# Zero products behind the first eight steps of TensorE in a gated cross-attention kernel

## What was changed

A function `keep_clock(n)` issues two products of the zero tile (512 columns each) into the path bank of batch 2, which no step has used by then. It is called behind each of PE's first eight steps. It waits for nothing and signals nothing; the order of the other steps stays.

```diff
+            def keep_clock(n):
+
+                for _ in range(2):
+                    mm(bank(2), zeros[:, 0:P], zeros[:], start=True, stop=True)
+
...
             warm_up()
             project_k(0)
+            keep_clock(0)
             rows_T(0, 0)
+            keep_clock(1)
             project_k(1)
+            keep_clock(2)
             project_q(0)
+            keep_clock(3)
             lora_1()
+            keep_clock(4)
             rows_T(0, 1)
+            keep_clock(5)
             scores0(0, 0)
+            keep_clock(6)
             lora_2()
+            keep_clock(7)
             project_v(0)
             scores0(1, 0)
             project_q(1)
```

## What the kernel has to compute

```python
x = x + jnp.tanh(g_xattn[0]) * _L0_xattn_ref(_layernorm(x), ctx_768, Wq, Wk, Wv, Wo, bo)    # 4 heads
x = x + jnp.tanh(g_ffn[0]) * _L0_ffn_ref(_layernorm(x), W, b, lora_down, lora_up, down_aux, up_aux)
x = x + jnp.tanh(g_xattn[1]) * _L1_xattn_ref(_layernorm(x), ctx_768, ctx_768, Wq, bq, Wk, bk, Wv, bv)
x = x + jnp.tanh(g_ffn[1]) * _L1_ffn_ref(_layernorm(x), W_qkv, b_qkv, W_gate, b_gate, W_experts, b_experts)

# _L0_xattn_ref, where the change acts
qp = q @ Wq.T
kp = kv @ Wk.T
vp = kv @ Wv.T
scores = jnp.einsum('bhqd,bhkd->bhqk', qh, kh) * scale
# _L0_ffn_ref: the low-rank weight
lilora_weight = up_aux @ (lora_up @ (lora_down @ down_aux))
```

## Where the time went without the edit

| what | value |
|---|---|
| profiled execution, its own time | 134.2 us |
| span of its slowest core (core 2) | 132.3 us |
| spans of the eight cores | 128.9 to 132.3 us |
| busy share: PE, DVE, POOL, ACT | 91%, 72%, 68%, 66% |
| PE's share of the chain of waits that ended last | 55% |
| idle time of PE ahead of `project_k(0)`, core 2 | 1.66 us |
| idle time of PE ahead of the first mx transpose (21.36 us), core 2 | 0.41 us |

### One profiled run, no edit

How to read it: one execution, slowest core, us unless ns; L and a number is a source line. 1 busy time by engine, 2 the same in 40 slices (tenths; PEclk the granted TensorE clock), 3 DMA queues, 4 the chain that set the end, 5 groups by cost and what they waited for, 6 DMA issues and landing times.

```text
span 132.3 us, 3914 instructions; the slowest of 8 cores (128.9 to 132.3 us)
## 1 busy us (share of the span) xinstructions
PE 120.6 (91%) x1485; PEld 91.1 (69%) x1485; DVE 95.8 (72%) x219; ACT 87.2 (66%) x185; POOL 89.8 (68%) x137
## 2 busy tenths in 40 slices
PE   6958998999998999799997999999999999999980
PEld 2223565978776779688986888887866866768860
DVE  0086689985599465489876989889966977396861
ACT  3138667697536887566277777568588988398920
POOL 8756278069998799986472752965166389679491
PEclk9985599999999999999999999999999998999999
DMA  3888999446000393000530065000000000001111
GB/s 71 201 248 269 288 278 299 171 116 248 2 0 5 28 306 149 0 5 0 128 115 0 0 132 230 0 7 0 0 0 5 2 2 0 5 0 40 35 39 36
DMA packets 6454, 11.44 MB, mean 86 GB/s; under 512 B 1036, under 2 KB 2468, under 8 KB 6436
## 3 DMA queue, kind: packets, MB, share of 16 engines
q1 hardware_dynamic: 6436, 11.20, 29.1%
HBM read 10.74 MB, written 0.46 MB: 85 GB/s over the span
## 4 chain that ended last, share of the span: by engine, by line
PE 55%; DVE 10%; POOL 9%; ACT 9%; issue 7%; DMA 5%; SPq 2%; POOLq 1%; DVEq 0%; ACTq 0%
PE path_ps L385 21%; PE quad L385 18%; DMA ctf<-in_ctx_T 5%; PE quad L639 4%; PE quad L447 4%; DVE mx L1220 4%; POOL ln_rs L1503 2%; PE quad L620 2%; POOL xres L1585 2%; PE path_ps L468 2%; POOL p_lo L1514 2%; POOL ln_sh L1506 1%; ACT xn L878 1%; PE quad L515 1%; PE quad L644 1%
## 5 line engine op out<-in xcount | busy, mean ns | idle before, releaser
L1585 POOL TENSOR_TENSOR xres<-xres,lin 112x256 f32<-112x256 f32 x32 | 27.2, 854 | 8.9 <-ACT lin L974 7.4
L974 ACT ACTIVATE lin<-quad,cgS 112x256 f32<-112x256 f32 x32 | 13.4, 472 | 6.2 <-PE quad L385 6.0
L1514 POOL TENSOR_TENSOR p_lo<-pT,p_hi 125x896 f16<-125x896 f32 (+1 forms) x8 | 11.6, 1466 | 4.2 <-ACT p_hi L906 4.2
L878 ACT ACTIVATE xn<-xres,ln_sh,ln_rs 112x255 f32<-112x255 f32 (+1 forms) x16 | 9.6, 598 | 6.1 <-POOL ln_sh L1506 5.8
L385 PE MATMUL quad<-wexs_hi,xT_hi 128*112 128x512 f16 x32 | 12.6, 393 | 0.0
L385 PE MATMUL quad<-wexs_hi,xT_lo 128*112 128x512 f16 x32 | 12.3, 385 | 0.0
L385 PE MATMUL quad<-wexs_lo,xT_hi 128*112 128x512 f16 x32 | 12.3, 384 | 0.0
L1302 DVE TENSOR_REDUCE mx<-quad 112x8 f32<-112x896 f32 x8 | 8.6, 1087 | 3.9 <-PE quad L620 3.8
L1503 POOL TENSOR_TENSOR ln_rs<-ln_ve,cst 112x1 f32<-112x1 f32 x16 | 9.3, 581 | 2.4
L1310 DVE TENSOR_TENSOR p_lo<-pT,p_hi 112x896 f16<-112x896 f32 x8 | 9.9, 1247 | 1.3 <-ACT p_hi L963 1.3
L1500 POOL TENSOR_SCALAR ln_ve<-ln_mv 112x1 f32<-112x1 f32 x16 | 4.5, 282 | 9.1 <-DVE ln_mv L1195 8.3
(11 more groups left out here) (211 smaller groups left out, 448.1 us busy)
## 6 DMA issues: line engine op xcount, KB each, us to landing
wex<-in_w_exp SPq DMA_DIRECT2D x4, 512.0 KB, 4.9
keys<-in_ctx_n SPq DMA_DIRECT2D x4, 384.0 KB, 5.3
lin<-in_w_lin SPq DMA_DIRECT2D x5, 256.0 KB, 6.8
last_ex<-in_last_rows SPq DMA_DIRECT2D x4, 256.0 KB, 5.4
ctf<-in_ctx_T SPq DMA_DIRECT2D x2, 375.0 KB, 5.9
wex<-in_ctx_T SPq DMA_DIRECT2D x2, 375.0 KB, 8.3
last<-in_last_rows SPq DMA_DIRECT2D x1, 516.0 KB, 8.2
wqk<-in_w_qk SPq DMA_DIRECT2D x1, 512.0 KB, 8.2
```

The source lines that it names most:

```text
L878: act.activation(xn[b][:, 0:w], xres[:, b, 0:w], ACT.Identity, bias=ln_sh[b][:], scale=ln_rs[b][:])\
L974: act.activation(part[:, e, :], shared("EFHI"[j], b)[0:LQ, 0, n * D:(n + 1) * D], ACT.Identity, scale=cgS[b][:, e:e + 1]).then_inc(weighed ...
L1514: pool.tensor_tensor(p0(p_lo, b)[:, :, cs, :, 0:LQ].rearrange("p r c j q -> p r (c j) q"), p0T(b)[:, :, cs].rearrange("p r c (j q) -> p r ...
L1585: pool.tensor_tensor(xres[:, b], xres[:, b], part[:, e, :], ALU.add).then_inc(added.sem(b), 1)
```

## Timing with the edit

Run time went up by 1.7%.

The kernel took 135.66 us (median of 4 runs, 135.54 to 136.64) against 133.69 us of the kernel before beside it (4 runs): a ratio of 1.0171, with a 95% interval of 1.0125 to 1.0216, so it is slower. The ratios and intervals are taken over the fast runs of both kernels and are not the quotients of the medians shown (here 1.015). The profiled execution took 135.54 us; the spans of its cores were 132.0 to 133.8 us.

The account below looks back on a forecast made before the run. PE was taken to bound the kernel. Core 2's span: 132.3 + 3.0 (products) + 0.3 (lower clock) - 1.6 (clock regained) = 134.0 us; 1.3 to 1.9 us between span and measured time led to 135.4 us, range 133.5 to 137.0.

Parts of the forecast that it names:

- TensorE bounds the stretch, and a delay there reaches the end: Behind core 2's 0.61 us gap before the first transposes, PE's list runs without pause, so added work delays everything that follows.
- The price, 3.0 us on the path: Sixteen 512-column products at full clock are 3.4 us; the first pair fits the gap, so about 3.0 us lie on the path.
- The first pair fills a wait of 0.61 us on the slowest core: On core 2, ahead of the first transposes, PE waits 0.61 us for ScalarE; the first pair (0.43 us) fits in.
- the clock then gives 1.6 us back: With the gap filled, core 2 may return to full clock about 3.3 us earlier, giving back half, 1.6 us.
- The fall itself came before the first zero product: On core 2 the clock fell around 9.2 us, before the first zero product could run, so that fall stays.
- the 0.3 us of the forecast: Added to core 2's span for zero products that run at the lower clock: 0.3 us.
- the slowest core before ended 3.4 us behind the fastest because of the clock: Core 2, at the lower clock for part of the start, ends 3.4 us behind core 4, showing such delay reaches the end.
- The rival of the prediction: Products hold the clock on all cores, some VectorE waits shrink, time about 133 us; chance of within 1% was 0.31.

## Review

### Why the prediction was right, and which of its steps were not

The forecast was 135.4 us, slower by 1.4%, and the time measured was 135.66 us, 1.7% slower (ratio 1.0171, 1.0125 to 1.0216). The main cause of the loss is the plain TensorE time of the sixteen zero products: nearly all of them sit where TensorE works through its list without a gap, and the delay reaches the end. A pair takes 0.43 us at full clock (13.18 to 13.61 us on a core that kept its clock), eight pairs 3.4 us. With products of half the columns, and as many of them, the time was 134.59 us (ratio 1.0097), about half of the loss. The sum came out near for reasons that were in part not the forecast's: steps 3 and 4 below did not hold as stated.

1. **TensorE bounds the stretch, and a delay there reaches the end: right.** From the first transpose of the row maxima on, a core at full clock took 110.3 us before and 110.3 us after, with 102.64 us of TensorE in both.

2. **The price, 3.0 us on the path: right for the products, about 0.4 us too much for a core at full clock.** On such cores seven pairs behind the first transposes are 3.0 us. But from those transposes to that of the row maxima one core took 8.10 us before (10.46 to 18.56 us) and another 10.73 us after (10.93 to 21.66 us), 2.6 us more. The missing 0.4 us was a hold: the projection of the next keys, up to the step behind it, ran from 10.68 to 12.68 us before and from 11.58 to 13.18 us after. VectorE finished an operand of it at 11.13 us before, behind the start, and at 11.41 us after, ahead of it; its first four matmuls took 0.84 and 0.64 us, so half of the hold is explained by this. Those two cores end 3.1 us apart, as the first transposes also began 0.47 us later. In the timed executions, cores with a mean clock of at least 0.994 ended at 130.13 us on average before and at 132.58 us after, 2.45 us more. Waits that the prediction did not count, as the core that it read had none, add to the difference. Before, two cores waited 0.85 and 0.67 us for the load of the low-rank weights; after, none did, as the zero products took that time.

3. **The first pair fills a wait of 0.61 us on the slowest core, and the clock then gives 1.6 us back: not borne out, as the slowest core after had no such wait.** The fall itself came before the first zero product, as forecast, and the slow clock did cost less after. From the first transposes to that of the row maxima the slowest core took 9.80 us before (11.56 to 21.36 us), 1.70 us more than a core at full clock; after, it took 10.97 us (11.85 to 22.82 us), 0.24 us more than a core at full clock. That is 1.5 us back, near the 1.6 us of the forecast. But these are different cores in different executions, and the pair did not bring it about. ScalarE had the transposes' data ready at 10.72 us, the first projection ended at 11.00 us, and without the pair there would have been no wait to fill. The pair cost this core its whole 0.85 us, not the 0.3 us of the forecast. That the sum still came out is partly luck: the context load was taken up at 9.58 us on this core, and at 10.27 us on the slowest core before.

   What goes with the length of the slow stretch is the wait itself. In the six traces 21 cores fell to the lower clock between 7.7 and 10.5 us. Three of them stayed there about twice as long as the others, to about 16 us, and these are the three that waited 0.61, 0.68 and 0.95 us for the transposes' data in that stretch. The other 18 waited at most 0.46 us there, with or without a pair. On the core with 0.61 us the granted clock was still 0.51 (the level of 1.2 GHz) from 13.5 to 16 us; on the slowest core after, without a wait, it was 1.00 there. The Trainium skill, "TensorE: Matmul & The Clock Gate", section "Part 1: The HAM clock gate", calls the throttled state the default and says that "activity releases the throttle"; the two traces agree, 0.51 with the wait and 1.00 without it. With all pairs but the first, a core with a wait of 0.68 us stayed at 0.50 to 16 us and ended at 135.2 us, and that kernel took 136.96 us (ratio 1.0255). Its interval and that of the whole change overlap. No trace shows a pair that shortened a slow stretch, so what the first pair is worth to the clock is not shown.

4. **The reading that failed: that the slowest core before ended 3.4 us behind the fastest because of the clock.** The first transposes on these two cores began at 11.56 and 10.46 us, 1.1 us apart, and the chain of the slow one leads there through a load:

```profile
3.52 6.74 DMA ctf<-in_ctx_T
10.27 0.51 ACT kvs L865
...
10.81 0.61 ACT xn L878
...
11.56 0.61 PE path_ps L468 x2
```

The load landed at 10.26 us and `xn` was ready at 11.42 us, so these 1.1 us would have stayed at full clock too. Another 1.7 us came from the clock between there and the row maxima (9.80 for 8.10 us), and 0.6 us later in the kernel. Nor did the time hang on this core alone. Another core ended 0.1 us before it: it kept its clock to 16 us, waited 0.85 us for the load of the low-rank weights, and had a granted clock of 0.58 from 16.0 to 19.7 us. Two runs show what that means for the clock's worth. With the first pair alone, the time was the same as before (ratio 1.0024, 0.998 to 1.0069), though none of its eight traced cores stayed at the lower clock as long as the slowest core before; four of them waited for the low-rank weights, 0.47 us on the slowest core. And with the whole change and a longer warm-up, no core lost its clock between the first projection and 24 us in the trace, yet the time was 135.69 us: the slowest core, at a clock of 1.000, waited 1.59 us for data behind a context load. Where the clock did not set the slowest core, a load did.

The rival of the prediction, that the added products hold the clock on all cores and the time stays at about 133 us, did not come about: three of eight traced cores still fell. And where the clock was held on all cores by the longer warm-up, the price of the products stayed, at 135.69 us.

Left open: what the longer warm-up is worth without the zero products behind it, which no run shows; and whether filling a wait of 0.6 us or more under the lower clock shortens the slow stretch, for which a trace with such a wait filled would be needed.

### What to carry to other kernels

Dummy products that keep the clock up are free only where TensorE waits anyway; in a list without gaps each costs its columns at the granted clock, here 0.215 us for 512 columns, and the clock can give back no more than the slow stretch had lost. Look first at where the clock falls: six more zero products before that point held the clock in the trace, while no run here shows that fillers behind it shorten the slow stretch. Held clocks are not yet a faster kernel: with these six, on top of the other sixteen, the time was 135.69 us. Check on the slowest core after the change whether the wait that was to be filled is still there. Before counting the clock as the difference between a fast and a slow core, follow the chain of waits of both back to the first start that differs: it may be a load.

### What was not expected of the hardware

A wait of 0.61 to 0.95 us inside the slow stretch went with a clock that stayed at the lower level until about 16 us, on three cores of three kernels; the 18 other cores that fell near 9 us waited at most 0.46 us there and were back by 14 us.

The idle time ahead of the first projection does not tell by its length whether the clock falls. With 13 products at the start it was 1.0 to 3.2 us. A core with 1.66 us fell (core 2 before), another with 1.66 us did not (core 6 of the kernel without the first pair, at 1.00 to 24 us), and one with 3.16 us did not either:

```profile
8.75 1.06 PE L452 MATMUL quad<-kvA,linw_hi 128*128 128x375 f16 x4 [3.16 <-POOL kvA L1591]
```

This is core 7 after; its clock was at 1.00 from there to 24 us.

The column of the granted clock is not borne out over the zero products at the very start. It says 1.00 from 0 to 6.4 us on core 0 before, but there they started 0.43 us apart (3.29, 3.71, 4.14, 4.57 us), as pairs at the lower clock do later (0.425 us a product).
